# Mixer as one flat pipeline over 16 chunks, weights streamed, silu by tanh

## What was changed

The loop over batches is gone: the mixer is unrolled as 16 chunks of 8 steps. A unit is 2 chunks (256 tokens). The projections, convolution, dt, cumulated decay and gates of a unit (`ahead_at`) are spread over the 16 steps ahead of its chunks, among the steps of the unit before; for the first unit these 16 steps hold no heads. The states carry on from chunk to chunk inside a batch as before. TensorE does in a step: arguments for two steps on, then `works_at(n)`, then the heads (before: arguments, heads, work). The decay arguments have 2 banks (before 4), handed over one at a time, and the heads of a chunk 2. W_in is no longer kept: pairs of 128 columns are read into a ring of three, once for each unit; the gate columns are scaled once and kept in DRAM for that. silu(v) is 0.5 v (1 + tanh(v/2)): ScalarE makes the tanh and VectorE the product, the 0.5 is moved into other factors. The last tap of the convolution and the bias are made by ScalarE; three taps stay on VectorE, 256 wide. The sum of squares is made from ScalarE's squares and a column of ones (before: 8 matmuls of 128 x 128 and a diagonal). The decay of the state is spread to channels by one bf16 matmul per tile over 96 rows (before three of 32). Cut to its core:

```diff
+UNITS = 2 * BATCH
+CHUNKS = NT
+UT = 2 * P
+STEPS = 2 * NG
+ALL_STEPS = range(-STEPS, CHUNKS * NG + NG + 3)
+CHANNEL_STEPS = {3: [0], 4: [1, 2], 5: [3, 4], 6: [5, 6], 7: [7], 8: [8], 10: [9]}
+GATE_STEPS = {11: [0], 12: [1, 2], 13: [3, 4], 14: [5, 6], 15: [7]}
+TURN_STEPS = {9: [0], 10: [1], 11: [2], 12: [3], 15: [4]}
...
+def ahead_at(n):
+    u, s = divmod(n, STEPS)
+    u += 1
+    if not 0 <= u < UNITS:
+        return []
+    names = []
+    if s == 0:
+        names += [("hT", u, 0), ("hT", u, 1)]
+    names += [("ch", u, j) for j in CHANNEL_STEPS.get(s, [])]
...
+    names += [("turn", u, p) for p in TURN_STEPS.get(s, [])]
+    names += [("z", u, j) for j in GATE_STEPS.get(s, [])]
+    return names
...
+def works_at(n):
+    return chunk_at(n) + ahead_at(n)
...
-        win = sb("win", [P, KH, PROJ])
+        wring = [sb(f"wring{i}", [P, KH, UT]) for i in range(TRIO)]
...
+                def weight_load(i):
+                    tile = weights[i]
+                    if i >= TRIO:
+                        filled(sp, weights[i - TRIO])
+                    if tile[0] == "pair":
+                        c0 = DI + CH[2 * tile[2]] * P
+                        src = w_in[:, :, c0:c0 + UT]
+                    else:
+                        src = zw_d[tile[2]]
+                    sp.dma_start(wring[i % TRIO][:, :, :], src).then_inc(w_ld[i % TRIO], 16)
...
+                def arg(n):
+                    c, a = divmod(n, NG)
+                    f = a // 4
+                    if a % 4 == 0:
+                        pe.wait_ge(rows_in[f], 64 * (c + 1))
+                    for i in range(2):
+                        j = 2 * n + i
+                        if j == 0:
+                            pe.wait_ge(s_row2, 6)
+                        if j >= 2:
+                            pe.wait_ge(s_exp, j - 1)
+                        g = (a % 4) * 2 + i
+                        nc.tensor.matmul(bank[j % 2][:, :], st[:, f, g * P:(g + 1) * P], mv[:, f, g * 512:(g + 1) * 512],
+                                         start=True, stop=True).then_inc(s_arg, 1)
...
+                for n in ALL_STEPS:
+                    if 0 <= n + 2 < CHUNKS * NG:
+                        arg(n + 2)
+                    for name in works_at(n):
+                        work(name)
+                    if 0 <= n < CHUNKS * NG:
+                        heads(n)
...
-                    for q in range(NQ + 1):
-                        for a in range(NG):
-                            n = q * NG + a
-                            if n + 2 < NQ * NG:
-                                arg(*divmod(n + 2, NG))
-                            if q < NQ:
-                                heads(q, a)
-                            for name in work_at(q, a):
-                                work(name)
...
+                    elif tile[0] == "pair":
...
+                        nc.scalar.activation(pre[p][:, :, TAPS - 1:], t[:, :].rearrange("p (i t) -> p i t", i=2), ACT.Copy)
+                        for side in range(2):
+                            c = CH[2 * p + side]
+                            ins = nc.scalar.activation(cv[i % 3][:, side, :], t[:, side * UT:(side + 1) * UT], ACT.Identity,
+                                                       bias=cvp[:, c, TAPS:TAPS + 1], scale=cvp[:, c, TAPS - 1:TAPS])
...
+                    elif tile[0] == "zpair":
+                        half = ring(tile)
+                        t = filled(act, tile)
+                        nc.scalar.activation(half[:, :, :].rearrange("p i t -> p (i t)"), t[:, :], ACT.Tanh,
+                                             scale=0.5).then_inc(s_th, 1)
...
+                    nc.vector.scalar_tensor_tensor(out=now if p else BC[u % 2][:, :, :], in0=th[at % TRIO][:, :, :], scalar=1.0,
+                                                   in1=now, op0=ALU.add, op1=ALU.mult).then_inc(s_silu, 1)
...
+                for n in range(-STEPS, CHUNKS * NG + NG + 4):
+                    c, a = divmod(n, NG)
+                    u, s = divmod(n, STEPS)
+                    if 0 <= n < CHUNKS * NG:
+                        dve.wait_ge(s_exp, 2 * n + 2)
+                        heads = M[n % 3][:, :].rearrange("p (h t) -> p h t", t=P)
+                        nc.vector.tensor_tensor(heads, heads, cbm[c % 2][:, :].rearrange("p (o t) -> p o t", o=1)
+                                                .broadcast_to([P, GRP, P]), ALU.mult).then_inc(s_m, 1)
+                    for name in works_at(n - 1):
+                        leave(name)
...
+                    if s in (6, 7) and u + 1 < UNITS:
+                        softplus(u + 1, s - 6)
+                    if a == 5 and 0 <= c < CHUNKS:
+                        gate(c, 0)
+                    if a == 0 and 0 < c <= CHUNKS:
+                        gate(c - 1, 1)
```

More of the change, by code:

```diff
@@ L48 @@
 CH = [8, 9, 0, 1, 2, 3, 4, 5, 6, 7]
-TURNED = [0] + list(range(2, NCH))
-def plan_banks():
[L58 to L87, removed]
@@ new lines @@
+CHUNKS = NT
+UT = 2 * P
+STEPS = 2 * NG
+TRIO = 3
+ALL_STEPS = range(-STEPS, CHUNKS * NG + NG + 3)
+CHANNEL_STEPS = {3: [0], 4: [1, 2], 5: [3, 4], 6: [5, 6], 7: [7], 8: [8], 10: [9]}
+GATE_STEPS = {11: [0], 12: [1, 2], 13: [3, 4], 14: [5, 6], 15: [7]}
+TURN_STEPS = {9: [0], 10: [1], 11: [2], 12: [3], 15: [4]}
+CONST = 25
+def ahead_at(n):
[7 more added lines that the diff above has]
+    names += [("ch", u, j) for j in CHANNEL_STEPS.get(s, [])]
+    if s == 3:
+        names += [("dt", u)]
+    if s == 8:
+        names += [("cum", u)]
+    if s == 10:
+        names += [("cumT", u)]
+    names += [("turn", u, p) for p in TURN_STEPS.get(s, [])]
+    names += [("z", u, j) for j in GATE_STEPS.get(s, [])]
+    return names
@@ new lines, in chunk_at @@
+def chunk_at(n):
+    c, a = divmod(n, NG)
+    q = c % NQ
+    names = []
+    if a == 0 and 0 <= c < CHUNKS and q > 0:
+        names += [("inter", c, 0), ("inter", c, 1)]
+    if a == 1 and 0 < c <= CHUNKS:
+        names += [("wo", c - 1, 0), ("ss", c - 1)]
+    if a == 2 and c > 1:
+        names += [("lg", c - 2)]
+    if a == 2 and 0 < c <= CHUNKS:
+        names += [("wo", c - 1, 1)]
+    if a == 3 and 0 <= c < CHUNKS and q < NQ - 1:
+        names += [("u", c, 0), ("u", c, 1)]
+    if a == 4 and -1 <= c < CHUNKS - 1:
+        names += [("cb", c + 1)]
+    if a == 7 and c > 0:
+        names += [("h2T", c - 1)]
+    if a == 7 and 0 <= c < CHUNKS - 1 and (c + 1) % NQ > 0:
+        names += [("ex", c + 1, 0), ("ex", c + 1, 1)]
+    return names
@@ new lines, in works_at, with tile_of, is_last @@
+def works_at(n):
+    return chunk_at(n) + ahead_at(n)
+def tile_of(name):
+    if name[0] == "ch":
+        return ("pair", name[1], name[2] // 2)
+    if name[0] == "z":
+        return ("zpair", name[1], name[2] // 2)
+    if name[0] == "wo":
+        return ("wo", name[1])
+    return name
+def is_last(name):
+    return name[2] % 2 == 1 if name[0] in ("ch", "z", "wo") else True
+def plan_banks():
+    uses, closed, place, is_open = [0] * 8, [0] * 8, {}, set()
+    at = 0
+    for n in ALL_STEPS:
+        for name in works_at(n):
+            at += 1
+            tile = tile_of(name)
+            if tile not in place:
+                k = min((k for k in range(4, 8) if k not in is_open), key=lambda k: closed[k])
+                uses[k] += 1
+                place[tile] = (k, uses[k])
+                is_open.add(k)
+            if is_last(name):
+                is_open.discard(place[tile][0])
+                closed[place[tile][0]] = at
+    return place
@@ new lines, in closes, with plan_tanh, plan_weights @@
+def closes(n):
+    return [tile_of(w) for w in works_at(n) if is_last(w)]
+def plan_tanh():
+    order = []
+    for m in range(-STEPS, CHUNKS * NG + NG + 8):
+        order += [t for t in closes(m - 2) if t[0] == "zpair"]
+        order += [t for t in closes(m - 4) if t[0] == "pair"]
+    return order
+def plan_weights():
+    order = []
+    for n in ALL_STEPS:
+        for name in works_at(n):
+            if name[0] in ("ch", "z") and tile_of(name) not in order:
+                order.append(tile_of(name))
+    return order
@@ L119, in build @@
 def build(nc, ins, out):
     x, cT, wmod, w_in, w_out, convp, vecs, mup, nw, dcol, gwT, wexp, bexp = ins
-    plan = plan_banks()
     mod_d = nc.dram_tensor("mod_d", [BATCH, 6 * HID], F32, kind="Internal").ap()
-    cum_d = nc.dram_tensor("cum_d", [HEADS, 3, SEQ], BF16, kind="Internal").ap()
+    cum_d = nc.dram_tensor("cum_d", [UNITS, HEADS, 3, UT], BF16, kind="Internal").ap()
+    zw_d = nc.dram_tensor("zw_d", [4, P, KH, UT], F32, kind="Internal").ap()
     x2_d = nc.dram_tensor("x2_d", [NT * P, HID], F32, kind="Internal").ap()
@@ L1045, in experts @@
-def experts(nc, wexp, bexp, mod_d, x2_d, h2_d, acc_d, out, bank, ident, upto, ones, top_v, top_i):
+        tv = sb("tv", [P, NT, 8])
+        ti = sb("ti", [P, NT, 8], U32)
+        mixer(nc, x, cT, wmod, w_in, w_out, convp, vecs, mup, nw, dcol, gwT,
```

(7 more changed lines are left out.)

1692 lines of the change are left out of this document (902 added, 790 removed).

## The program it belongs to

```python
h = layernorm(x) * (1 + ca) + sa
proj = h @ W_in * mup                        # z 1024, xBC 1280, dt 64
xBC = silu(conv_b + sum(conv_w[:, k] * shifted(xBC, k) for k in range(4)))
dt = softplus(dt + dt_bias); dA = exp(dt * -exp(A_log))
state = state * dA + (dt * x_t) * B_t        # for each token
y = state . C_t + D * x_t
g = y * silu(z)
x = x + ga * ((g * rsqrt(mean(g * g) + eps) * norm_w) @ W_out)
h = layernorm(x) * (1 + cb) + sb
x = x + gb * moe(h)                          # top 4 of 32, gate/up/down
```

## The kernel as it stood

| what | value |
|---|---|
| median of 3 runs | 1546.89 us |
| the profiled execution, its time / its span | 1545.86 / 1544.1 us |
| PE, DVE, ACT, POOL busy | 1325.4, 859.6, 457.2, 479.4 us |
| mean granted TensorE clock | 0.877 |

### Its profile

The page is one execution under the profiler, slowest core; times in us unless marked ns, Lnnn a source line. Parts: engine busy times, 40 slices in busy tenths (PEclk is TensorE's granted clock), DMA queues, the critical chain, the costliest instruction groups (busy, mean ns, idle before and its releaser), DMA issues. The chain is left out here.

```text
span 1544.1 us, 19459 instructions
## 1 busy us (share of the span) xinstructions
PE 1325.4 (86%) x6230; PEld 715.3 (46%) x6230; DVE 859.6 (56%) x1413; ACT 457.2 (30%) x900; POOL 479.4 (31%) x371
## 2 busy tenths in 40 slices
PE   5689889798989798888889895499999999999960
PEld 1444556344556344455445562345455455455430
DVE  1865665375676365773666664734444444444437
ACT  0136322145222254331363221222222222222210
POOL 4102442102541012531024421224444444444430
PEclk9699877898888898878997788599999999999985
DMA  9010100100000100010100003797789798875548
GB/s 378 30 55 1 33 24 21 63 8 10 25 23 28 62 2 11 32 35 14 56 10 24 24 21 136 286 365 198 208 250 363 211 345 266 243 199 92 97 80 325
DMA packets 64231, 179.73 MB, mean 116 GB/s; under 512 B 14724, under 2 KB 14980, under 8 KB 58884
## 3 DMA queue, kind: packets, MB, share of 16 engines
q1 hardware_dynamic: 39992, 117.79, 21.0%
q0 software_dynamic: 18848, 46.02, 14.0%
q10 hardware_dynamic: 5296, 14.63, 2.4%
HBM read 134.05 MB, written 44.37 MB: 116 GB/s over the span
## 5 line engine op out<-in xcount | busy, mean ns | idle before, releaser
L1467 PE MATMUL bank<-wr,xT 128*128 x672 | 304.1, 596 | 0.2 <-issue 0.2
L1425 POOL DMA_INDIRECT acc_d<-yo,idx x82 | 130.1, 1587 | 241.9 <-DVE yo L1556 238.4
L1467 PEld LDWEIGHTS bank<-wr,xT 128*128 128x128 f32 x672 | 128.5, 192 | 160.6 <-issue 160.6
L1534 DVE TENSOR_TENSOR gu<-bank,br 128x512 f32<-128x512 f32 x84 | 58.1, 691 | 219.2 <-PE bank L1467 219.2
L1483 PE MATMUL bank<-wr,at 128*128 x328 | 154.4, 593 | 0.0
L1007 DVE TENSOR_TENSOR pre<-pre,cbm 128x1024 f32<-128x1024 f32 x88 | 144.4, 1655 | 6.3 <-ACT pre L788 6.3
L595 PE MATMUL bank<-hT,win 128*128 128x512 f32 x320 | 147.3, 609 | 0.0
L788 ACT ACTIVATE pre<-bank 128x512 f32<-128x512 f32 x176 | 94.8, 600 | 147.5 <-PE bank L631 147.3
L1516 ACT ACTIVATE at<-bank 128x256 f32<-128x256 f32 x83 | 31.8, 383 | 337.4 <-PE bank L1474 337.4
L696 PE MATMUL bank<-wout,yg 128*128 128x512 f32 x256 | 112.9, 594 | 0.0
L1418 POOL DMA_INDIRECT xg<-h_d,idx x88 | 87.3, 992 | 66.7 <-issue 52.5
(11 more groups left out here) (243 smaller groups left out, 1913.0 us busy)
## 6 DMA issues: line engine op xcount, KB each, us to landing
wr<-in_wexp SPq DMA_DIRECT2D x32, 1536.0 KB, 9.5
br<-in_bexp SPq DMA_DIRECT2D x32, 512.0 KB, 10.2
acc_d<-zero SPq DMA_DIRECT2D x2, 4352.0 KB, 18.9
x_in<-in_x SPq DMA_DIRECT2D x5, 1024.0 KB, 5.3
win<-in_w_in ACTq DMA_DIRECT2D x1, 4736.0 KB, 31.3
x_t<-in_x SPq DMA_DIRECT2D x16, 256.0 KB, 2.7
x_d<-x_t SPq DMA_DIRECT2D x16, 256.0 KB, 2.0
h_d<-h SPq DMA_DIRECT2D x16, 256.0 KB, 2.0
```

Of the source, the lines that this page charges most:

```text
L1425: pool.indirect_dma_start(acc_d[s % 2], rows(s), yo[s % 4][:, :], None, compute_op=ALU.add).then_inc(scattered[s % 2], 16)
L1467: product = nc.tensor.matmul(GUB[c][:, :], xT[c][:, k * P:(k + 1) * P], part(wr, rings[u + LAG], k * 2 * FF, 2 * FF), start=(k == 0), stop ...
```

## Expected

TensorE was taken to bound the kernel where the change acts: 201 us per batch instead of 220, 76 us over four, plus 5 us of start-up, so 1547 - 81 = 1466 us, range 1420 to 1525.

## Measured

The edit saved 9.4% of the run time.

The change makes the kernel faster by 9.4%: 1400.89 us (median of 4 runs, 1400.54 to 1407.66) against 1548.48 us of the kernel before, ratio 0.906, 95% interval 0.902 to 0.910. The forecast was 1466 us with 1420 to 1525: the direction was right, but the measured time lies 65 us under the forecast and under the range.

The account below looks back on a forecast made before the run.

Parts of the forecast that it names:

- The forecast's 81 us: Whole gain forecast, all in the mixer: 76 us over four batches plus 5 us at start-up, 1547 to 1466 us.
- TensorE bounds the mixer: In one mixer batch of the kernel before, TensorE is the limit, busy 193.9 of 220 us, VectorE 131.6.
- TensorE's own work falls by a few us per batch, 194 to about 187: Mixer: TensorE's work per batch falls to about 187 us, through a third of the decay broadcasts.
- At most about 100 us of waits can go: Mixer hand-over waits, 26 us per batch, cap the removable waiting at about 100 us; the expert stage stays unchanged.
- Other work under way while a mask product is made: The next 256 tokens' projections, convolution and transposes, among 128 head steps, occupy TensorE during mask products; no separate size.
- With the heads last in a step, the product has that work's time to finish: Mixer steps: putting heads after other work gives VectorE's mask product that work's time to finish; no separate size.
- VectorE from 132 to about 150 us per batch: Mixer: VectorE grows to about 150 us per batch from 18 tanh-form products and smaller softplus tiles; convolution near 28.
- TensorE 93% full: Mixer: with VectorE at 80% of TensorE, TensorE is 93% busy, so 201 us per batch instead of 220.
- Start-up gives 5 us: Mixer start, 70 us with TensorE busy 41: streaming weights begins the pipeline sooner, gaining 5 us.
- The way to slower, steps of 7 us for want of slack: Two argument banks and five tied in-order engines: 128 mixer steps of 7 us, 1588 us total; slower given 0.08.

## Afterwards

### Why the prediction had the direction right and the size wrong

The forecast was 1466 us from 1547; measured were 1400.9 from 1548.5. The main cause of the measured outcome is TensorE's clock. In the mixer of the kernel before it stood at half (1.2 of 2.4 GHz) for 274 us, in the new one for 80, and TensorE was busy for 241.5 and 65.7 us of these. Half of the difference in busy time, 88 us of the 144.8 us gained, is what the clock gave back; 38.8 us are idle time that went, and the remaining 18 us are work removed. The forecast's 81 us were 28 of work, 48 of waits and 5 of start-up, and nothing for the clock.

The split rests on this check: TensorE's busy time less half of what lies in half-clock windows should be the work alone. It gives 697 us for the kernel before, 699 for that kernel with useless matmuls in its gaps (these taken off) and 699 for it with the second norm's transposes one step later; 679 for the new kernel, 683 for it with the heads ahead of the other work in a step, 679 with ScalarE's silu in place of its tanh and 673 with the transposes one step earlier. With a quarter of the projections' matmuls it gives 498, where 679 less the 178 by which the projections' busy time fell is 501. So it is good to some 6 us.

- "TensorE bounds the mixer": right. Per batch it was busy 193.9 of 220 us, and it still is the fullest engine, 91.3% between the first mask product and the last gate.
- "TensorE's own work falls by a few us per batch, 194 to about 187": this is the step that failed. The work itself fell by 18 us in the mixer, 4 to 5 per batch, near the forecast; but busy time was taken as work at a fixed rate, and it fell by 106 us, 26 per batch, mostly since the clock stood at full for more of it. The page before had the signs: the granted clock of 0.80 to 0.83 in the chunks' windows against 0.91 where the projections ran, and small f32 matmuls of 400 ns.
- "At most about 100 us of waits can go": true of idle time, which fell by 38.8 us from 133.6, but not a bound on the gain, since a wait of 2.25 us was followed by about 13 us at half clock. That this coupling is real was shown by filling the gap with 58.8 us of useless matmuls: half-clock time fell from 274 to 121 us and the kernel before became 46 us faster.
- "Other work under way while a mask product is made": right, for the projections. With three quarters of their matmuls left out, 178 us of work, the new kernel gained only 41 us, idle time doubled and the half-clock time rose to 221 us. In the old kernel one shift was tried: with the second norm's transposes one step later it took 1533 us against 1545, and in the profiled execution the gap moved to the heads.
- "With the heads last in a step, the product has that work's time to finish": the order itself is worth nothing measurable. With the heads first the new kernel took 1396.3 us: the waits for the mask product grew from 6.3 to 24.7 us, others shrank, and half-clock time stayed (81 us against 80). That the arguments are made two steps ahead and either order has the projections in the step may be why; no run tested it.
- "VectorE from 132 to about 150 us per batch": too much. Over the mixer it went from 560.2 to 587.4 us, 7 per batch. The convolution is as forecast (112.9 us in all), but the mask products, forecast at their old length, took 185.7 us and not 206.9; their mean fell from 1.62 to 1.45 us, perhaps since fewer of them ran beside a GpSimd product, which no run tested.
- "TensorE 93% full": 91.3% (88.1% before), near enough. The waits of 31 us at the batch boundaries are gone.
- "Start-up gives 5 us": under-sized. The first mask product stands at 86.6 us and not at 137.8, and the tail after the last gate is 21.7 us and not 36.8. Part of the first difference is work that only moved: 256 tokens are projected ahead of the first step and not 512. The loop's last turn prepared the first batch once more, 16 matmuls of projections and 16 of dt that nobody read, an estimated 22 us of TensorE at the mean of their lines (0.91 and 0.44 us each); that was in the code and was missed.
- The way to slower, steps of 7 us for want of slack: a step took 5.45 us (698.2 over 128). Two banks for the arguments cost 13.8 us of waits where four had cost 3.9.

The tanh form is what made the mixing possible at this price. With the silu function put in its place and all else kept, there were 119 more table loads of 1.28 us each, and the kernel took 1464 us, 63 more. The Trainium skill, "ScalarE: Activation LUTs", under "Table sets: the hidden batching unit", lists tanh in the set of exp; the trace agrees: the new kernel loads a table twice in the mixer, the old one 27 times.

What stays open: which of the removed batch barrier, the finer units and the spread projections gave how much of the clock. Only the projections' share was tested, and with three quarters of them gone the barrier was still absent. The new kernel has fewer half-clock stretches (16 for 26) and also shorter ones (5 us for 10), and no run separates what prevents a fall from what ends it sooner. The gaps of the old kernel were filled with matmuls of 512 columns alone, so it is not shown that small ones would have done as well.

### What to carry to other kernels

Read the granted clock in windows of a microsecond beside TensorE's busy time before pricing a wait: a short wait that comes back in each iteration can cost several times its own length in the work behind it (filling 28 us of such waits saved 106 us of TensorE's time, before the filler's own 59). Independent dense matmuls in the same in-order stream as small dependent ones can be worth keeping for this alone: leaving out 178 us of them gained 41. When the functions of two phases are to be mixed on ScalarE, choose forms that share a table first.

### What was not expected of the hardware

After a gap of 2.25 us TensorE's clock stood at 0.50 for about 13 us of work without a break (407 to 420 us before); useless matmuls in the gap kept it at 1.00. In the same chunk of the kernel before, a mask product that takes 1.22 us alone took 2.95 us beside a GpSimd product:

```profile
406.08 2.91 POOL L844 TENSOR_TENSOR xdt<-x_t,dt 128x1024 f32<-128x1024 f32 x1
...
407.13 2.95 DVE L1007 TENSOR_TENSOR pre<-pre,cbm 128x1024 f32<-128x1024 f32 x1
...
414.19 1.22 DVE L1007 TENSOR_TENSOR cv<-cv,cbm 128x1024 f32<-128x1024 f32 x1
```

The Trainium skill, "GPSIMD Engine Reference", says in "Specifications" that GpSimd's SBUF interfaces are shared with VectorE, with contention for VectorE instructions that have two SBUF inputs, as this product has; the trace agrees. No run took GpSimd's work away, so that the one slows the other is read from the overlap alone.
